# Two layers of attention: group-norm factors and rounded halves made by GpSimd instead of VectorE and ScalarE

**Profiler page.** One profiled execution on the slowest core, in us unless ns is written; L12 is line 12 of the kernel. 1 busy time (PEld: TensorE's weight loads), 2 busy tenths in 40 slices (PEclk: granted clock), 3 DMA queues, 4 the chain that ended last, 5 costly groups with the idle time before them and its releaser, 6 DMA issues.

```text
span 285.3 us, 4528 instructions
## 1 busy us (share of the span) xinstructions
PE 278.7 (98%) x1585; PEld 236.5 (83%) x1585; DVE 231.4 (81%) x449; ACT 185.6 (65%) x345; POOL 68.9 (24%) x83
## 2 busy tenths in 40 slices
PE   8989999999999999999999999999999999999995
PEld 7867888888888787888888888888888888888894
DVE  2879977898788999978788899978688687868962
ACT  3699577857876755756576656575575666576541
POOL 1938114713337040250202002410100101000000
PEclk9999999999999999999999999999999999999999
DMA  6202223110010202001000020120301112011212
GB/s 170 51 2 65 41 38 45 37 24 15 0 37 3 34 8 31 7 3 37 0 28 11 0 38 3 37 41 0 74 2 37 38 18 58 0 39 37 49 35 67
DMA packets 12614, 8.98 MB, mean 31 GB/s; under 512 B 2672, under 2 KB 11632, under 8 KB 12592
## 3 DMA queue, kind: packets, MB, share of 16 engines
q0 software_dynamic: 1680, 3.96, 7.9%
q1 hardware_dynamic: 10480, 4.66, 6.4%
q10 hardware_dynamic: 432, 0.07, 0.1%
HBM read 6.56 MB, written 2.13 MB: 30 GB/s over the span
## 4 chain that ended last, share of the span: by engine, by line
PE 86%; DVE 6%; ACT 5%; issue 1%; DVEq 0%; ACTq 0%
PE y L1014 28%; PE scores L971 26%; PE pT L989 17%; PE aux L934 4%; PE aux L918 3%; ACT probs L597 2%; DVE nscores L794 2%; PE aux L913 2%; PE aux L850 1%; PE scores L939 1%; PE scores L1014 1%; DVE pT_lo L808 1%; ACT pT_hi L591 1%; PE aux L844 1%; DVE q_lo L654 1%
## 5 line engine op out<-in xcount | busy, mean ns | idle before, releaser
L794 DVE TENSOR_SCALAR_CACHE_REDUCE nscores<-scores,c_all 128x1024 f32<-128x1024 f32 x64 | 82.0, 1281 | 21.1 <-PE scores L971 20.4
L808 DVE TENSOR_TENSOR pT_lo<-pT,pT_hi 128x512 fp32r<-128x512 f32 x128 | 82.0, 682 | 7.0 <-ACT pT_hi L591 6.9
L591 ACT ACTIVATE pT_hi<-pT 128x512 fp32r<-128x512 f32 x128 | 69.2, 595 | 21.5 <-PE pT L989 20.8
L597 ACT ACTIVATE probs<-nscores,neg_max 128x1024 f32<-128x1024 f32 x64 | 74.0, 1155 | 4.8 <-DVE nscores L794 4.7
L989 PE MATMUL pT<-ident,probs 128*128 128x128 f32 x512 | 66.9, 273 | 1.3 <-DVE pT_lo L808 1.3
L989 PEld LDWEIGHTS pT<-ident,probs 128*128 128x128 f32 x512 | 58.9, 142 | 6.9 <-issue 2.3
L1014 PE MATMUL y<-pT_hi,v_hi 128*128 128x512 f32 (+1 forms) x128 | 54.6, 427 | 0.7 <-DVE r_lo L738 0.7
L971 PE MATMUL scores<-r_hi,q_hi 128*128 128x512 f32 x128 | 51.7, 404 | 0.0
L971 PE MATMUL scores<-r_lo,q_hi 128*128 128x512 f32 x128 | 50.6, 396 | 0.0
L971 PE MATMUL scores<-r_hi,q_lo 128*128 128x512 f32 x128 | 50.2, 393 | 0.0
L1014 PE MATMUL y<-pT_lo,v_hi 128*128 128x512 f32 (+1 forms) x128 | 49.4, 386 | 0.0
(11 more groups left out here) (168 smaller groups left out, 291.0 us busy)
## 6 DMA issues: line engine op xcount, KB each, us to landing
inv_all<-inv_rows POOLq DMA_DIRECT2D x15, 256.0 KB, 4.5
x_in<-in_x_dram SPq DMA_DIRECT2D x8, 256.0 KB, 4.3
out_dram<-o_tok SPq DMA_DIRECT2D x7, 256.0 KB, 2.4
out_dram<-o_tok SPq DMA_DIRECT2D x2, 128.0 KB, 1.8
inv_rows<-inv_sum POOLq DMA_DIRECT2D x15, 2.0 KB, 9.5
w_in<-in_L_conv_w_qkv_dram SPq DMA_DIRECT2D x1, 192.0 KB, 3.3
w_in<-in_L_conv_wq_dram ACTq DMA_DIRECT2D x1, 64.0 KB, 2.9
w_in<-in_L_conv_wk_dram SPq DMA_DIRECT2D x1, 64.0 KB, 3.1
```

Source lines behind the costliest of these rows:

```text
L591: nc.scalar.activation(pT_hi[g % 2][:, PER * half:PER * (half + 1), P * q:P * (q + 1)], pT[half][:], ACT.Copy).then_inc(pT_hi_ready[half], 1)
L597: nc.scalar.activation(probs[n % PBUFS][:], nscores[n % 2][:], ACT.Exp, scale=-1.0, bias=neg_max[:, n:n + 1], accum_out=row_sum[:, n:n + 1 ...
L794: nc.vector.tensor_scalar(nscores[n % 2][:], scores[n % 2][:], c_all[:, n:n + 1], None, ALU.subtract, ALU.min, accum_out=neg_max[:, n:n + ...
L808: nc.vector.tensor_tensor(pT_lo[g % 2][:, rows, cols], pT[half][:], pT_hi[g % 2][:, rows, cols].bitcast(F32), ALU.subtract).then_inc(pT_lo ...
```

**Timings so far.**

- time, median of 3 runs: 287.2 us (286.93 to 287.75)
- the profiled execution's own time: 287.01 us
- its span: 285.3 us
- PE busy: 278.7 us (98%)
- VectorE (DVE) busy: 231.4 us (81%)
- ScalarE (ACT) busy: 185.6 us (65%)
- GpSimd (POOL) busy: 68.9 us (24%)
- granted TensorE clock: 0.999

**Computes.**

```python
# x: (4, 32, 32, 128) float32, N = 32*32 tokens of C = 128 channels per image
# layer 0
q, k, v = x @ wq + bq, x @ wk + bk, x @ wv + bv
attn = softmax(q @ k.T * C ** -0.5, axis=-1)       # 1024 x 1024 for each image
x = (attn @ v) @ wp + bp + x
# layer 1
h = group_norm(x, 32 groups, eps=1e-3) * gamma + beta
q, v, k = split(h @ w_qkv + b_qkv, 3)
attn = softmax(scale * (q @ k.T), axis=-1)
x = (attn @ v) @ w_out + b_out + x
```

**Modification.** Three things are altered. GpSimd, not ScalarE, rounds x of images 1 to 3 (r_hi from r) and the values of layer 0 (v_hi from x_in); it made the rests of both already. All three Newton steps and the factors of the group norm go from VectorE to GpSimd, where a step is four operations in place of three; the means and variances are made one step later for the first pair, the variance's own arithmetic stays with VectorE, and GpSimd makes the scaled weights one step earlier. The transpose of image 1's second half is done in step 4 and in the bank aux, in place of step 2 and the bank y.

```diff
--- before.py
+++ after.py
@@ -127,14 +127,13 @@
                 put(at + c, 0, "v", s, c)
         if s + 1 < B:
             put(at + 1 if first else at + 2, 0, "xT", s + 1, 0)
-            put(at + 2 if first else at + 3, 0, "xT", s + 1, 1)
+            put(at + 4 if first else at + 3, 0, "xT", s + 1, 1)
         elif s + 1 < STAGES and (s + 1) % PAIR == 0:
             pair = (s + 1 - B) // PAIR
-            put(at - 1, 1, "mean", pair, 0)
-            put(at, 1, "var", pair, 0)
-            for i in range(1, NEWTON_STEPS):
-                refine_at[at + i - (not last_input)] = (pair, i)
-            weights_at[fold_at - 1] = pair
+            put(at - (not last_input), 1, "mean", pair, 0)
+            put(at + last_input, 1, "var", pair, 0)
+            refine_at[at + last_input + 1] = pair
+            weights_at[fold_at - 2] = pair
             put(fold_at - 1, 0, "bias", pair, 0)
             put(fold_at, 0, "Me", pair, 0)
             put(fold_at + 1, 0, "bias2", pair, 0)
@@ -166,7 +165,7 @@
 
     bank_of = dict.fromkeys(aux_number, "aux")
     bank_of |= {("xT", 0, 0): "pT0", ("xT", 0, 1): "pT1", ("M", 0, 0): "y", ("u", 0, 0): "scores1", ("q", 0, 1): "pT0",
-                ("q", 0, 2): "y", ("xT", 1, 1): "y"}
+                ("q", 0, 2): "y"}
     in_bank = {name: [aux_at[k] for k in aux_order if bank_of[aux_at[k]] == name] for name in bank_of.values()}
 
     def q_cols(s, c):
@@ -313,6 +312,8 @@
         bn_ready = sem("bn_ready")
         mv_ready = sem("mv_ready")
         gn_step = sem("gn_step")
+        guess_ready = sem("guess_ready")
+        refine_step = sem("refine_step")
         shift_ready = sem("shift_ready")
         spread_ready = sem("spread_ready")
         w_ready = sem("w_ready")
@@ -418,6 +419,8 @@
             nc.gpsimd.affine_select(out=ident[:], in_=ident[:], compare_op=ALU.not_equal, fill=1.0, base=0,
                                     pattern=[[-1, P]], channel_multiplier=1).then_inc(ident_ready, 1)
 
+            POOL_STEPS = 4 * NEWTON_STEPS + 2
+
             def row_products(s, c):
 
                 if s:
@@ -460,6 +463,27 @@
             for n in range(SLOTS):
                 if n in dots_at:
                     row_products(*dots_at[n])
+                if n in refine_at:
+                    pair = refine_at[n]
+                    step = pair * POOL_STEPS
+                    pool.wait_ge(guess_ready, pair + 1)
+                    for i in range(NEWTON_STEPS):
+                        nc.gpsimd.tensor_tensor(rstd_sq[:], rstd[:], rstd[:], ALU.mult).then_inc(refine_step, 1)
+                        pool.wait_ge(refine_step, step + 1)
+                        nc.gpsimd.tensor_tensor(newton[:], rstd_sq[:], half_var[:], ALU.mult).then_inc(refine_step, 1)
+                        pool.wait_ge(refine_step, step + 2)
+                        nc.gpsimd.tensor_scalar(newton[:], newton[:], 1.0, 1.5, ALU.mult, ALU.add).then_inc(refine_step, 1)
+                        pool.wait_ge(refine_step, step + 3)
+                        nc.gpsimd.tensor_tensor(rstd[:], newton[:], rstd[:], ALU.mult).then_inc(refine_step, 1)
+                        pool.wait_ge(refine_step, step + 4)
+                        step += 4
+                    nc.gpsimd.tensor_tensor(gn_a[:], rstd[:], gn_affine[:, 0:1].broadcast_to([P, PAIR]), ALU.mult
+                                            ).then_inc(refine_step, 1)
+                    pool.wait_ge(refine_step, step + 1)
+                    nc.gpsimd.tensor_tensor(gn_ma[:], gmean[:], gn_a[:], ALU.mult).then_inc(refine_step, 1)
+                    pool.wait_ge(refine_step, step + 2)
+                    nc.gpsimd.tensor_tensor(gn_b[:], gn_affine[:, 1:2].broadcast_to([P, PAIR]), gn_ma[:], ALU.subtract
+                                            ).then_inc(shift_ready, 1)
                 if n in weights_at:
                     pair = weights_at[n]
                     pool.wait_ge(shift_ready, pair + 1)
@@ -476,6 +500,9 @@
                                                 ).then_inc(w_ready, 1)
                 for (kind, s, c), u in uses(n, 0):
                     if kind == "xT":
+                        cols = slice(c * COLS, (c + 1) * COLS)
+                        pool.wait_ge(*freed((kind, s, c)))
+                        nc.gpsimd.tensor_copy(r_hi[s][:, cols], r[s][:, cols]).then_inc(x_split, 1)
                         pool.wait_ge(x_split, (s - 1) * CHUNKS + c + 1)
                         split_rest(s, slice(c * COLS, (c + 1) * COLS), x_lo_ready)
                 g = group_at.get(n - 2, FIRST_GROUPS)
@@ -493,6 +520,10 @@
                 if n in values_at:
                     s, c = values_at[n]
                     rows = slice(PER * c, PER * (c + 1))
+                    if s >= 2:
+                        pool.wait_ge(y_ready, CHUNKS * (s - 1))
+                    pool.wait_ge(x_ready[s][c], 16)
+                    nc.gpsimd.tensor_copy(v_hi[s % 2][:, rows, :], x_in[s % 2][:, rows, :]).then_inc(v_hi_ready, 1)
                     pool.wait_ge(v_hi_ready, s * CHUNKS + c + 1)
                     nc.gpsimd.tensor_tensor(v_lo[s % 2][:, rows, :], x_in[s % 2][:, rows, :],
                                             v_hi[s % 2][:, rows, :].bitcast(F32), ALU.subtract).then_inc(v_lo_ready, 1)
@@ -527,8 +558,6 @@
                         nc.scalar.activation(r_hi[b][:, cols], row, ACT.Copy).then_inc(aux_hi, 1)
                     else:
                         nc.scalar.activation(r[b][:, cols], row, ACT.Copy).then_inc(freed(use)[0], 1)
-                        act.wait_ge(*freed(use))
-                        nc.scalar.activation(r_hi[b][:, cols], r[b][:, cols], ACT.Copy).then_inc(x_split, 1)
                 elif kind == "o":
                     i = outs.index(s)
                     w = groups[s][1]
@@ -597,14 +626,6 @@
                     nc.scalar.activation(probs[n % PBUFS][:], nscores[n % 2][:], ACT.Exp, scale=-1.0,
                                          bias=neg_max[:, n:n + 1], accum_out=row_sum[:, n:n + 1]
                                          ).then_inc(exp_ready, 1)
-                if n in values_at:
-                    s, c = values_at[n]
-                    rows = slice(PER * c, PER * (c + 1))
-                    if s >= 2:
-                        act.wait_ge(y_ready, CHUNKS * (s - 1))
-                    act.wait_ge(x_ready[s][c], 16)
-                    nc.scalar.activation(v_hi[s % 2][:, rows, :], x_in[s % 2][:, rows, :], ACT.Copy
-                                         ).then_inc(v_hi_ready, 1)
                 for use, u in uses(n, 1):
                     evacuate(use, u)
 
@@ -613,28 +634,7 @@
 
             nc.vector.memset(warm[:], 0.0).then_inc(warm_ready, 1)
             VAR_STEP = 2
-            NEWTON_STEP = VAR_STEP + 3
-            FACTOR_STEP = NEWTON_STEP + 3 * NEWTON_STEPS
-            GN_STEPS = FACTOR_STEP + 2
-
-            def refine(pair, i):
-
-                step = pair * GN_STEPS + NEWTON_STEP + 3 * i
-                dve.wait_ge(gn_step, step)
-                nc.vector.tensor_tensor(rstd_sq[:], rstd[:], rstd[:], ALU.mult).then_inc(gn_step, 1)
-                dve.wait_ge(gn_step, step + 1)
-                nc.vector.tensor_tensor(newton[:], rstd_sq[:], half_var[:], ALU.mult).then_inc(gn_step, 1)
-                dve.wait_ge(gn_step, step + 2)
-                nc.vector.scalar_tensor_tensor(rstd[:], newton[:], 1.5, rstd[:], ALU.add, ALU.mult
-                                               ).then_inc(gn_step, 1)
-                if i == NEWTON_STEPS - 1:
-                    dve.wait_ge(gn_step, step + 3)
-                    nc.vector.tensor_scalar(gn_a[:], rstd[:], gn_affine[:, 0:1], None, ALU.mult).then_inc(gn_step, 1)
-                    dve.wait_ge(gn_step, step + 4)
-                    nc.vector.tensor_tensor(gn_ma[:], gmean[:], gn_a[:], ALU.mult).then_inc(gn_step, 1)
-                    dve.wait_ge(gn_step, step + 5)
-                    nc.vector.tensor_scalar(gn_b[:], gn_ma[:], -1.0, gn_affine[:, 1:2], ALU.mult, ALU.add
-                                            ).then_inc(shift_ready, 1)
+            GN_STEPS = VAR_STEP + 2
 
             def read_aux(use, u):
 
@@ -702,9 +702,7 @@
                                             ).then_inc(gn_step, 1)
                     dve.wait_ge(gn_step, step + 2)
                     nc.vector.tensor_scalar(rstd[:].bitcast(I32), guess[:], -1.0, float(RSQRT_BITS), ALU.mult, ALU.add
-                                            ).then_inc(gn_step, 1)
-                    dve.wait_ge(*freed(use))
-                    refine(s, 0)
+                                            ).then_inc(guess_ready, 1)
                 elif kind == "bias":
 
                     dve.wait_ge(aux_ready, u + 1)
@@ -825,8 +823,6 @@
                     sum_products(*dots_at[n - 1])
                 for use, u in uses(n, 1):
                     read_aux(use, u)
-                if n in refine_at:
-                    refine(*refine_at[n])
 
         @block.tensor
```

**Outcome.** The edit saved 1.1% of the run time.

The changed kernel takes 284.19 us (283.95 to 284.58), the kernel before 287.35 us in the same comparison: 3.16 us less, ratio 0.9893 with a 95% interval of 0.9881 to 0.9905.

What follows compares the result with a forecast made beforehand. PE, busy 98% of the span, was taken as the bound, with about 2.3 us of waits to win. Terms 1.2 + 0.7 + 0.3 = 2.2 us took 287.2 to 285.0 us, range 284.1 to 286.6.

Steps and rivals of the forecast that it cites:

- What bounds the kernel: TensorE, and only its own few waits can be won.: Whole kernel: PE is busy 98% of the span; almost anything taken from VectorE, ScalarE or GpSimd elsewhere is hidden.
- All that can be won is about 2.3 us.: PE's shown waits: 1.3 us before transposes of probabilities, 0.7 before a product y, 0.3 before the matmul of means.
- The start: ScalarE's two evacuations and two roundings of image 1 stand in the chain; worth 1.2 us.: At the start, 1.84 us leave ScalarE; VectorE passes on at most 1.55, PE can give back 1.3; counted 1.2.
- The means, asked for a step later: 0.3 us.: At the matmul of the means: asked for one step later, they no longer hold PE, winning 0.3 us.
- Newton off VectorE starts the next tile 1 us earlier and ends the wait before y: 0.7 us.: Near 105 us VectorE is late; without its Newton step the next tile starts about 1 us earlier, winning 0.7 us.
- The second pair's Newton steps are worth nothing.: Second pair of images: its Newton steps lie where PE has no gap, so moving them wins nothing.
- Strongest way to the other side: GpSimd late.: GpSimd, in order and slower, delivers late; PE waits some 3 us at first y products or bias matmuls: 288.2 us; slower 0.05.

**Why the prediction was right, and where its sizes were off.**

The forecast was faster, by 2.2 us to 285.0 us. Measured were 3.16 us and 284.19 us, inside its range by 0.09 us at the low end. The main cause of the outcome is that TensorE, the bound, no longer waits for ScalarE and VectorE at four points (before two groups of transposes of the probabilities, before the matmul of the means and before a product y): in the trace it is 1.58 us earlier by step 6 of 64, 0.60 us more by step 26 and 0.85 us more before step 27. With 0.10 us at the second pair of images, where no wait is shown, it is 3.12 us in all, and nowhere else does its pace differ.

- *What bounds the kernel: TensorE, and only its own few waits can be won.* Right: ACT lost 7.5 us of work and DVE 2.0 us, and little but what stood before a wait of PE counted. *All that can be won is about 2.3 us.* Wrong: 3.16 us were. Nothing in the reasoning stood behind more than 2.3 us, so that the range reached down to 284.1 us and held the result is margin and luck.
- *The start: ScalarE's two evacuations and two roundings of image 1 stand in the chain; worth 1.2 us.* The mechanism was right, the term too small: 1.58 us. With only the roundings moved to GpSimd, 1.10 us were won there, all at the first of the two waits; the second stayed. With only the transpose of x moved later, the first wait shrank by 0.73 us, but the second grew by 0.50, since the evacuation and rounding of that half then stood behind the values' rounding in step 4; 0.33 us were kept. These add up to 1.43 us: the two together shorten the second wait, which neither does alone, and no run isolates why.
- *The means, asked for a step later: 0.3 us.* Too small: 0.60 us. It is a matter of place alone: with the Newton steps on GpSimd but the means where they were, PE still waited 0.3 us for the means (mv), and was no earlier at step 24; with the means and variances a step later but the Newton steps on VectorE, the 0.60 us were there.
- *Newton off VectorE starts the next tile 1 us earlier and ends the wait before y: 0.7 us.* With the Newton steps and factors moved to GpSimd, the means and variances where they were and the roundings still ScalarE's, that tile's minimum started at 105.81 us against 106.70 and TensorE won 0.92 us; in the full change 0.85 us. But the prediction passed over why one operation on two elements a partition took 1.24 us where its like took 0.16. It was not the arithmetic: it was held by a subtraction of GpSimd with 512 columns that ran beside it and ended within 0.01 us of it. With that subtraction moved two steps away and every Newton step left on VectorE, the operation took 0.16 us and TensorE was 0.95 us earlier before step 27. So moving the Newton steps to GpSimd is one of at least four cures. The roundings on GpSimd alone gave 0.94 us there too, because GpSimd no longer waited for ScalarE and its subtraction was over before the Newton step began. The means, variances and Newton steps a step later, all on VectorE, gave 0.85 us, because the Newton step came after the subtraction. The full change holds three of the four, and each would do. The gains of the parts overlap mainly for that reason and don't add up: roundings 2.11, group norm 1.60 and transpose 0.41 us alone, 3.12 together.
- *The second pair's Newton steps are worth nothing.* Nearly: 0.10 us. Some 0.06 us of that also show in three of the four kernels that leave the second pair's Newton steps on VectorE and at their steps; no run isolates the cause.
- *Strongest way to the other side: GpSimd late.* It didn't happen. Its 512-column rounding took 0.61 us, as ScalarE's 0.63; the 15 small operations of the factors took 4.1 us, from 107.08 to 111.15, and PE had no wait for them. What the Newton steps on GpSimd do secure is this date: with means and variances a step later but all Newton steps on VectorE, the factors came at 118.7 us, TensorE waited 2.13 us for them, and the kernel took 288.36 us against 287.2. Some 0.9 us of that delay is the same kind of hold: gn_a took 1.12 us there, beside a subtraction of GpSimd, against 0.23 elsewhere.

That the sizes came out low is for the most part one error of reading, 0.54 of the 0.92 us between forecast and trace: the idle time shown was taken for the loss. A 512-column matmul's row shows 0.39 us, but the next one starts 0.23 us after it, so idle counted from the shown end leaves out some 0.16 us of a wait. The starts of the operations about the wait before y, before and then after the change:

```profile
109.17 1.03 PE L989 MATMUL pT<-ident,probs 128*128 128x128 f32 x8
110.86 0.50 PE L1014 MATMUL y<-pT_hi,v_hi 128*128 128x512 f32 x1 [0.66 <-DVE r_lo L738]
```

```profile
107.72 1.03 PE L985 MATMUL pT<-ident,probs 128*128 128x128 f32 x8
108.52 0.47 PE L1010 MATMUL y<-pT_hi,v_hi 128*128 128x512 f32 x1
```

From start to start 1.69 us before and 0.80 after: 0.89 us lost where 0.66 idle are shown. At the first transposes that waited:

```profile
16.17 0.27 PE L856 MATMUL aux<-ident,w_in 128*128 128x128 f32 x1
17.50 1.16 PE L989 MATMUL pT<-ident,probs 128*128 128x128 f32 x8 [1.06 <-DVE pT_lo L808]
```

```profile
16.36 0.27 PE L852 MATMUL aux<-ident,w_in 128*128 128x128 f32 x1
16.55 1.17 PE L985 MATMUL pT<-ident,probs 128*128 128x128 f32 x8
```

1.33 - 0.19 = 1.14 us against 1.06 shown. At the other transposes that waited, before and after:

```profile
22.06 0.40 PE L971 MATMUL scores<-r_lo,q_hi 128*128 128x512 f32 x1
22.72 1.16 PE L989 MATMUL pT<-ident,probs 128*128 128x128 f32 x8 [0.26 <-DVE pT_lo L808]
```

```profile
21.44 0.40 PE L967 MATMUL scores<-r_lo,q_hi 128*128 128x512 f32 x1
21.77 1.16 PE L985 MATMUL pT<-ident,probs 128*128 128x128 f32 x8
```

0.66 - 0.33 = 0.33 us against 0.26. At the means:

```profile
98.59 0.40 PE L1014 MATMUL y<-pT_lo,v_hi 128*128 128x512 f32 x1
99.25 0.35 PE L866 MATMUL aux<-mv,same_group 128*128 128x2 f32 x2 [0.27 <-DVE mv L768]
```

```profile
101.99 0.39 PE L1010 MATMUL y<-pT_lo,v_hi 128*128 128x512 f32 x1
102.22 0.28 PE L862 MATMUL aux<-mv,same_group 128*128 128x2 f32 x2
```

0.66 - 0.23 = 0.43 us against 0.27. Sum: 1.14 + 0.33 + 0.89 + 0.43 = 2.79 us won, 2.25 shown. Two small items lie in TensorE's own work: the four transposes of x took it 0.43 us in step 2 and lengthen step 4 by only 0.32, 0.11 us; and from the start of the matmuls of the means to the next matmul it is 0.22 us behind the wait and 0.14 without it, 0.08 us. With the 0.10 us at the second pair that is 3.08 of the 3.12 us; the last 0.04 stay unassigned.

**What to carry to other kernels.**

Where one engine is the bound, its few waits are the budget of every change to the others; take their size from start to start of its operations, not from the idle time shown behind ends that are modelled. Look at an operation that takes many times its usual duration before pricing its removal, and look at what GpSimd runs at that moment: here moving either of the two in time was enough, and two cures of one wait didn't add up. Work moved later to clear a wait needs its next deadline checked; here the factors' date decided between 1.6 us faster and 1.2 us slower.

**What the hardware showed that was not expected.**

VectorE operations with both inputs in SBUF were held by a 512-column subtraction of GpSimd running beside them, to its end: newton, 1.24 us in the kernel before, and gn_ma, 1.28 us in the kernel with the halves of image 3's values made later, against 0.16 us elsewhere; gn_a, 1.12 us in the kernel whose factors came late, against 0.23; and in the changed kernel qk, 1.29 us from 117.50 us, and dev_sq, 0.70 us, neither of which TensorE waited for:

```profile
103.00 0.70 DVE L690 TENSOR_TENSOR dev_sq<-dev 128x2 f32<-128x2 f32 x1
```

```profile
102.39 1.29 POOL L528 TENSOR_TENSOR v_lo<-x_in,v_hi 128x512 fp32r<-128x512 f32 x1
```

Both end at 103.7 us. Operations with an input from PSUM were not held: nscores took 1.28 us with GpSimd busy or idle. Nor was every small operation beside GpSimd: in the kernel with only the roundings moved, qk took 0.15 us from 118.03 us, inside a scaling of 128 columns that GpSimd ran from 117.66 to 118.29. The Trainium skill, SBUF — State Buffer, section "Who interferes with whom", has this as a rule: a VectorE instruction with two SBUF inputs contends with a GpSimd instruction that reads SBUF, and the second to start is blocked until the first ends. These traces agree in all five cases with a subtraction of GpSimd; the qk that ran inside GpSimd's scaling goes against it.

TensorE's granted clock, 1.00 up to 120 us, fell to 0.50 (1.2 GHz of 2.4) between 121 and 123 us in the kernel whose factors came late; the wait of 2.13 us had ended at 118.86, and matmuls had run since then without a wait. Its 512-column matmuls then started 0.43 us apart in place of 0.23. Between steps 27 and 30 that kernel lost 3.94 us against the kernel before: 2.29 at the wait, from start to start (2.52 between the matmuls about it, against 0.23), and 1.57 in the stretch at the lower clock (3.73 us for matmuls that took 2.16 in the kernel before). Its ten executions differ: six took 288.0 to 288.4 us at a mean granted clock of 0.999 or 1.0, two 289.4 us at 0.994 and two 291.6 us at 0.988. So from one execution to the next the lower clock goes with nothing, 1.1 to 1.4 us or 3.2 to 3.6 us more; the profile is of one of the two at 0.994, and where the clock fell in the others no trace shows. In the kernels before and after, the granted clock is 1.00 in every stretch up to 280 us.
